# A fused GNN kernel: normalisation moved to the end of the batch, the row for the second layer made on VectorE, and a different order of the first batch

## The chip, the cores and the metric

One core of one Trainium2 chip runs the whole program. Times are device microseconds (us) of that core. The kernel before took 374.67 us, the median of three runs (374.28 to 374.87). Its profiled execution is one of them.

Engine names in the rows: PE is TensorE's matmul, PEld its weight load, DVE is VectorE, ACT is ScalarE, POOL is GpSimd, SP is SyncE, which here only issues DMAs.

## The reference, cut to what matters

Two layers, each with a residual and a layer norm, over 16 batches of 512 nodes with 128 channels.

```
# first layer, for every batch (d = 128)
h      = relu(bn(conv1x1(x)));  h = bn(conv17(h));  x_conv = relu(h + x)
s      = x @ w_se.T + b_se                       # 3 values per node
A      = exp(-|s_n - s_m|^2) * adj
x_nmp  = A @ relu(x @ w_msg.T + b_msg)
r, z   = sigmoid(gates of x_conv, x_nmp, x);  n = tanh(gi_n + r * gh_n)
x      = layernorm(x + (1 - z) * n + z * x)
# second layer, which touches only nodes 0..24 of each batch
for g in 5 groups of nodes:  out_g = gcn(gcn(x[g], adj[g], W1, b1), adj[g], W2, b2)
x      = layernorm(x + sum_g softmax(fusion_w)[g] * out_g)
```

Nodes 25 to 511 get nothing from the second layer, so their second layer norm acts on an already normalised row and is folded into the scale of the first one. The rows of nodes 0 to 24 are also kept, normalised once, in `x1` for the second layer.

## The kernel before, in words

Every engine has its own instruction list, written out by hand, and runs it strictly in order; semaphores join the lists. There is no planner: the order of the calls is the schedule. Each list is a `first()` for batch 0, then a step for each of batches 1 to 15 (`batches`: step 1, a loop that holds steps 2 to 5 and runs three times, steps 14 and 15), then an end for the second layer. Odd and even steps differ, since two batches share one convolution. In step `b` an engine finishes batch `b-1` (gates, candidate, result, layer norm: the calls with `k = -1`) while it prepares `b+1` (distances, messages).

All matmuls in fp32 accuracy are three passes over a high and a low part: ScalarE writes the high part (`x_h`, `am_h`, `t_h`, `n_h`, `c_h`), VectorE subtracts it for the low part (`x_l`, `am_l`, `t_l`, `n_l`, `c_l`), and TensorE waits for both. The 17-tap convolution is computed as five products, `stream(0)` to `stream(4)`, of 15 or 18 matmuls each; two fall in an odd step, three in an even one.

The names that matter here:

- `gates` (lines 989, 991): ScalarE's tanh of `p_r` and `p_z`, the last ScalarE work of a step. `candidate` (995): tanh of `tt`, the first ScalarE work of the next step but for one `x_high` in even steps. `rows_factor` (935): writes `ab`. `mask_high` (1073): writes `am_h`.
- `gate_mid` (1308, 1310), `keep_share` (1317), `result` (1321, 1323), `rows_val` (1253), `mask_low` (1487): VectorE's list of an odd step begins in this order. `result` reads what `candidate` wrote; `rows_val` reads `ab`; `mask_low` reads `am_h` and gives `am_l`.
- `inner` (1267) makes two convolution inputs, `inner_high` (948, ScalarE) and `inner_low` (1272, VectorE) split them, and `stream(1)` on TensorE waits for both. `second_steps` (1276) prepares two other inputs. `rows_left` (1257) writes `left`, which SP copies to `right` (609) for the distances.
- `neighbours_low` (1377) gives `n_l`, for which `dist(q, 1)` on TensorE waits. `moments` (1336 to 1340) ends the statistics of the layer norm, POOL's `powers` (1208 to 1213) turns them into `rs` and `nb`.
- `normalise` on ScalarE (1055, four instructions, and 1058 for `x1`): step `b` normalises batch `b-2`, after `mask_high`. `store` (619) on SP then writes batch `b-2`.
- `load_adj` (565): SP loads the adjacency of batch `b+2` once the masks (`mask`, 1304) of batch `b+1` are done.

```
            def rows_val(n, k):
                after(dve, s_ab, n.pair(k + 1)); after(dve, s_valh, n.pair(k))
                STT(val, p_gh[:], brow[:, 0:1], ab, ALU.add, ALU.mult).then_inc(s_val, 1)
```

`after(engine, semaphore, count)` is a wait of the engine named; `n(k)` is the batch number plus `k`.

Of the kernel before, what the change touches and what calls it, by code (L numbers as in the profile page):

```python
# [90 lines left out]
def gnn_kernel(nc, xT, adjT, consts, vecs, w_rows, b_rows, w_c1, w_c2, w_ih, w_hh, w_msg, b_msg,  # L91
# [8 lines left out]
    with ctx:  # L100
# [13 lines left out]
        half = sb("half", [128, 2]); minus = sb("minus", [128, CH + 1])  # L114
# [51 lines left out]
        yn = sb("yn", [128, CH, D]); st = sb("st", [128, CH, 6]); mv = sb("mv", [128, CH, 2]); base = sb("base", [128, CH + 1]); rs = sb("rs", [128, CH + 1]); nb = sb("nb", [128, CH + 1]); nmr = sb("nmr", [128, CH + 1])  # L166
# [396 lines left out]
        def _(sp):  # L563
# [34 lines left out]
            def step(b, v, n):  # L598

                if static(b, B - 1):  # L600
                    sp.wait_ge(s_cx, PAIRS)
                    sp.dma_start(gw1, g_w1.rearrange("g p h -> p g h")).then_inc(s_gw1d, 16)
                if before(b, B - 2):
                    after(sp, s_ya, n(0))
                    sp.dma_start(xin[:, (v + 3) % 4, :], xT[(b + 3) % B, :, :]).then_inc(s_x[(v + 3) % 4], 16)
                if v % 2 and before(b, B - 2):
                    after(sp, s_left, n.pair(1))
                    for q in range(2):
                        sp.dma_start(full(right[q][64 * q:64 * q + KD, :]), full(left[64 * q + 32:64 * q + 32 + KD, :])).then_inc(s_right[q], 16)
                if not static(b, 1):  # L610
                    store(b - 2, v % 2, n(-1))
# [17 lines left out]
            store(B - 2, 0, B - 1)  # L629
# [296 lines left out]
        def _(act):  # L926
# [70 lines left out]
            def first():  # L997
# [8 lines left out]
                first_conv(o, 1, 0, ring[0])  # L1006
                act.wait_ge(s_w2d[0], 16)
                A(w0_h[:], wc2[:, 0::3, :], ACT.Copy).then_inc(s_whi, 1)
                first_conv(o, 2, 1, ring[1])
# [41 lines left out]
            def normalise(q, n, k, pair=None):  # L1051
# [5 lines left out]
                if pair is not None:  # L1057
                    A(x1[SLOT * q:SLOT * q + GN, pair, :], yn[0:GN, 0, :], ACT.Identity, bias=nb[0:GN, CH:CH + 1],
                      scale=rs[0:GN, CH:CH + 1]).then_inc(s_grow, 1)

            loop_pair = [None]

            def pair_of(b, v, k):

                if isinstance(b, int):
                    return (b + k) // 2
                return loop_pair[0] * 2 + (v + k) // 2
# [7 lines left out]
            def even(b, v, n):  # L1075
                if before(b, B - 2):
                    x_high(v, n, 2)
                candidate(n, -1)
                mask_high(n)
                normalise(0, n, -2, pair_of(b, v, -2))  # L1080
# [10 lines left out]
                gates(n)  # L1091

            def odd(b, v, n):
# [9 lines left out]
                if not static(b, 1):  # L1103
                    normalise(1, n, -2, pair_of(b, v, -2))
                if more:
                    msg_high(0, n, 1)
                else:
                    g_act.combined(act)
                node_rows(n, -1)
                gate_n(n)  # L1110
                if more:
                    inner_high(n)
                neighbours(n)
                if more:
                    middle_high(n)
                    exps(n, 1, 0)
                    first_sum(n, p_outer)
                    outer_high(n)
                    for c in range(1, CH):
                        exps(n, 1, c)  # L1120
                else:
                    act.wait_ge(s_ya, B - 1)
                    for i in EARLY:
                        g_act.channels(act, i)
                    normalise(0, n, -1, PAIRS - 1)
                gates(n)

# [4 lines left out]
            step(1, 1, Fixed(1))  # L1132
            with act.Fori(0, (B - 4) // 4) as i:
                loop_pair[0] = i
                for v in range(2, 6):
                    n = Looped(act, i, v)
                    step(n(0), v, n)
            for b in (B - 2, B - 1):
                step(b, b, Fixed(b))
# [23 lines left out]
        def _(pool):  # L1163
# [39 lines left out]
            def powers(n, k):  # L1203
# [6 lines left out]
                TT(nmr[:, 0:CH], mv[:, :, 0], rs[:, 0:CH], ALU.mult)  # L1210
                TT(nmr[:, CH:CH + 1], mv[:, 0, 0:1], rs[:, CH:CH + 1], ALU.mult).then_inc(s_nmr, 1)
# [31 lines left out]
        def _(dve):  # L1243
# [144 lines left out]
            def first():  # L1388
# [6 lines left out]
                x_low(0, z, 1)  # L1395
# [3 lines left out]
                TT(wrow_l[:], wrow[:], full(wrow_h[:]), ALU.subtract).then_inc(s_w1s, 1)  # L1399
                dve.wait_ge(s_brow, 32); dve.wait_ge(s_cst, 16)  # L1400
# [4 lines left out]
                outer(o)  # L1405
                dve.wait_ge(s_whi, 1)
                TT(w0_l[:], wc2[:, 0::3, :], full(w0_h[:]), ALU.subtract).then_inc(s_wlo, 1)
                outer_low(o)
                rows_val(o, 0)
# [13 lines left out]
                TT(u2[:, 0:G3 - 1, :], wc2[:, 0:TAPS - 2:3, :], wc2[:, 2::3, :], ALU.add).then_inc(s_wsum, 1)  # L1423
                dve.wait_ge(s_prm, 7); dve.wait_ge(s_out[0], 16); dve.wait_ge(s_out[1], 16)
                dve.wait_ge(s_sum[0], 1)
                STT(tiles(cv, 0), both(p_outer, TILE3), prm[:, P_H2:P_H2 + 1], tiles(xpad[:, 0:2], 0), ALU.mult, ALU.add).then_inc(s_w0, 1)
                dve.wait_ge(s_whi, 3)
                TT(w3_l[:], u3, full(w3_h[:]), ALU.subtract).then_inc(s_wlo, 1)
                neighbour_steps_first()
                dve.wait_ge(s_wtap, 1); dve.wait_ge(s_wsum, 3)  # L1430
                TT(u1, u2, wc2[:, 1::3, :], ALU.add).then_inc(s_wsum, 1)
                inner(o)
                dve.wait_ge(s_wsum, 4)
                TT(u2, u2, wc2[:, 1::3, :], ALU.subtract).then_inc(s_wsum, 1)
# [7 lines left out]
                dve.wait_ge(s_sum[3], 1); dve.wait_ge(s_w0, 1); dve.wait_ge(s_w2, 1)  # L1442
                STT(tiles(cv, 0), both(p_outer, TILE3), prm[:, P_N6:P_N6 + 1], tiles(cv, 0), ALU.mult, ALU.add)
                STT(tiles(cv, 1), both(p_outer, TILE3), prm[:, P_N3:P_N3 + 1], tiles(xpad[:, 0:2], 1), ALU.mult, ALU.add)
                STT(tiles(cv, 2), both(p_outer, TILE3), prm[:, P_N23:P_N23 + 1], tiles(cv, 2), ALU.mult, ALU.add).then_inc(s_v, 1)
                for c in range(CH):
                    mask(z, 0, c)
# [5 lines left out]
                msg_sum(z, 1, R_MSG)  # L1453
                dve.wait_ge(s_wgs, 1)
                TT(wg_l[:], wg, full(wg_h[:]), ALU.subtract).then_inc(s_wgs, 1)
                msg_low(1, z, 1)
# [11 lines left out]
                neighbours_low(z)  # L1468
                dve.wait_ge(s_deg, 1)
                CP(dg[:, 0, :], p_gi[0:CC, 0:PAIRS]).then_inc(s_dg, 1)  # L1470
                conv_low(z)
                x_low(0, z, 2)
                x_low(0, z, 3)
# [15 lines left out]
            def even(b, v, n):  # L1489
# [10 lines left out]
                if before(b, B - 2):  # L1500
                    x_low(v, n, 3)
                stats(n, -1)
                msg_low(1, n, 1)
                add_last(n)
                neighbours_low(n)
                moments(n, -1)
                conv_low(n)
                for c in range(CH):
                    mask(n, 1, c)

            def odd(b, v, n):
# [3 lines left out]
                result(n, -1)  # L1515
                if more:
                    rows_val(n, 0)
                if not more:
                    g_dve.columns(dve)
                mask_low(n)  # L1520
                if more:
                    msg_sum(n, 1, R_MSG)
                    neighbour_steps(n)
                    inner(n)
                    rows_left(n, 0)
                    inner_low(n)
                    second_steps(n)
# [10 lines left out]
                if more:  # L1538
                    outer_low(n)
                if more:  # L1540
# [6 lines left out]

            first()
            batches(dve, step)
# [60 lines left out]
```

## Time and profile before

| | |
|---|---|
| median of three runs | 374.67 us |
| profiled execution | 374.28 us |
| span of its trace, first to last instruction | 372.5 us |
| PE busy | 349.0 us, 94% |
| DVE busy | 329.7 us, 89% |
| ACT busy | 235.7 us, 63% |
| POOL busy | 56.8 us, 15% |
| DMA | 30.19 MB, 81 GB/s in the mean |

The trace is read by stretches: the first batch up to about 48 us, then pairs of an odd and an even step of about 40 us each, and from about 333 us the last batch with the second layer. Each line of the timeline gives start and duration in us, the engine, the line, the operation, what it writes and reads, and in brackets how long the engine had been idle and what released it. When two instructions follow each other without a dependence, the next starts some 0.1 us before the one ahead has ended.

### The profile page before, as it was taken

Reading aid. Unit: us, or ns where it says so; the run is one execution under the profiler, and the core shown is the slowest. Engines: PE = TensorE matmul, PEld = TensorE weight load, DVE = VectorE, ACT = ScalarE, POOL = GpSimd, SP = SyncE. Lnnn points to the kernel's source line nnn. Section 1 sums busy time; section 2 is a strip of 40 time slices with the busy share of each in tenths; the row PEclk is TensorE's granted clock in tenths of the full one; section 3 lists DMA queues with packets and bytes.
Section 4 is the critical chain, followed back from the end, with each engine's and each line's share of the span. In section 5 each row is a group of like instructions: output and inputs, shape, how many; then the busy total and the mean of one; then the engine's idle time right before and its main releaser. Section 6 shows DMA issues by size and latency. Waiting matters only on the chain. (4 is left out here: it accounts for less than half of the span.)

```text
span 372.5 us, 6217 instructions
## 1 busy us (share of the span) xinstructions
PE 349.0 (94%) x1851; PEld 297.9 (80%) x1851; DVE 329.7 (89%) x597; ACT 235.7 (63%) x393; POOL 56.8 (15%) x108
## 2 busy tenths in 40 slices
PE   4689998999999999999999999999999999899894
PEld 3577787997799788978899779978897889676673
DVE  3998799999999999998999999999999999996536
ACT  5561374747866594848674886659484863576661
POOL 6000100303020302011020302030202106040013
PEclk9999999999999999999999999999999999999998
DMA  7704140313114121404131302312140412221001
GB/s 229 243 2 126 58 143 11 122 48 122 32 51 150 60 82 40 153 16 141 39 114 55 130 25 79 115 59 82 39 157 12 141 39 62 81 71 32 28 2 50
DMA packets 27339, 30.19 MB, mean 81 GB/s; under 512 B 3098, under 2 KB 16338, under 8 KB 27322
## 3 DMA queue, kind: packets, MB, share of 16 engines
q1 hardware_dynamic: 26860, 29.87, 25.5%
q8 instruction: 8, 0.13, 0.1%
q10 hardware_dynamic: 462, 0.12, 0.1%
q14 instruction: 9, 0.07, 0.1%
HBM read 24.84 MB, written 4.40 MB: 78 GB/s over the span
## 5 line engine op out<-in xcount | busy, mean ns | idle before, releaser
L1208 POOL TENSOR_TENSOR rs<-base,cst 128x5 f32<-128x5 f32 x16 | 23.8, 1486 | 266.4 <-DVE base L1340 266.4
L642 PE MATMUL p_outer<-t_h,w_h 128*128 128x344 f32 x137 | 45.3, 331 | 6.5 <-issue 2.9
L968 ACT ACTIVATE am<-ring 128x512 f32<-128x512 f32 x56 | 32.6, 597 | 29.3 <-PE ring L642 29.2
L1304 DVE TENSOR_TENSOR am<-am,adj 128x512 f32<-128x512 f32 x64 | 43.4, 730 | 2.5 <-ACT am L968 2.5
L642 PE MATMUL p_outer<-t_h,w_l 128*128 128x344 f32 x137 | 44.0, 321 | 0.0
L642 PE MATMUL p_outer<-t_l,w_h 128*128 128x344 f32 x137 | 44.0, 321 | 0.0
L1487 DVE TENSOR_TENSOR am_l<-am,am_h 128x2048 fp32r<-128x2048 f32 x15 | 34.3, 2287 | 2.3 <-ACT am_h L1073 2.3
L642 PEld LDWEIGHTS p_outer<-t_h,w_h 128*128 128x128 f32 x137 | 25.8, 188 | 10.1 <-issue 4.3
L642 PE MATMUL p_middle<-t_h,w_h 128*128 128x344 f32 x95 | 31.2, 328 | 1.5 <-DVE rz L1439 1.5
L981 ACT ACTIVATE n_h<-ring 128x512 fp32r<-128x512 f32 x16 | 9.6, 598 | 35.8 <-PE ring L642 35.7
L642 PE MATMUL p_middle<-t_h,w_l 128*128 128x344 f32 x95 | 30.5, 321 | 0.0
L642 PE MATMUL p_middle<-t_l,w_h 128*128 128x344 f32 x95 | 30.5, 321 | 0.0
L1073 ACT ACTIVATE am_h<-am 128x2048 fp32r<-128x2048 f32 x15 | 28.5, 1901 | 0.0
L642 PE MATMUL ring<-right,left 128*128 128x512 f32 x62 | 25.8, 421 | 2.1 <-DVE n_l L1377 1.4
L1055 ACT ACTIVATE yoo<-yn,nb,rs 128x128 f32<-128x128 f32 x64 | 26.2, 485 | 0.0
L642 PEld LDWEIGHTS p_outer<-t_l,w_h 128*128 128x128 f32 x137 | 25.8, 188 | 0.3
L642 PEld LDWEIGHTS p_outer<-t_h,w_l 128*128 128x128 f32 x137 | 25.9, 189 | 0.0
L642 PE MATMUL ring<-am_h,m_h 128*128 128x512 f32 x60 | 24.3, 405 | 0.3 <-issue 0.3
L642 PE MATMUL ring<-am_h,m_l 128*128 128x512 f32 x60 | 23.5, 391 | 0.0
L642 PE MATMUL ring<-am_l,m_h 128*128 128x512 f32 x60 | 23.4, 390 | 0.0
L642 PEld LDWEIGHTS p_middle<-t_h,w_h 128*128 128x128 f32 x95 | 17.9, 189 | 1.8 <-issue 1.7
L642 PEld LDWEIGHTS ring<-right,left 128*128 128x128 f32 x62 | 11.5, 187 | 8.6 <-issue 5.1
(346 smaller groups left out, 959.6 us busy)
## 6 DMA issues: line engine op xcount, KB each, us to landing
adj<-adjT SPq DMA_DIRECT2D x64, 256.0 KB, 3.2
xpad<-xT SPq DMA_DIRECT2D x17, 256.0 KB, 2.8
out<-yoo SPq DMA_DIRECT2D x16, 256.0 KB, 2.3
wc<-w_c SPq DMA_DIRECT2D x2, 384.0 KB, 4.6
right<-left SPq DMA_DIRECT2D x15, 48.0 KB
wraw<-g_w SPq DMA_DIRECT2D x1, 640.0 KB
wc<-g_w SPq DMA_DIRECT2D x1, 640.0 KB, 4.4
wraw<-w_ih SPq DMA_DIRECT2D x1, 384.0 KB, 5.7
```

The costliest lines, as they stand in the source:

```text
L642: return nc.tensor.matmul(out_, w, x, start=start, stop=stop, skip_group_check=True)
L968: A(am[:, c, :], R_D[c][:], ACT.Exp).then_inc(s_e[c], 1)
L981: A(n_h[:], R_NMP[:], ACT.Copy).then_inc(s_nh, 1)
L1055: last = A(yo[q][:, c, :], yn[:, c, :], ACT.Identity, bias=nb[:, c:c + 1], scale=rs[:, c:c + 1])
L1073: A(am_h[:], am[:], ACT.Copy).then_inc(s_amh, 1)
L1208: TT(rs[:], base[:], cst[:, C_MH:C_MH + CH + 1], ALU.pow).then_inc(s_rs, 1)
L1304: TT(am[:, c, :], am[:, c, :], adj[:, c, :], ALU.mult).then_inc(s_am[c], 1)
L1487: TT(am_l[:], am[:], full(am_h[:]), ALU.subtract).then_inc(s_aml, 1)
```

## The change

Six things are edited.

1. ScalarE's `normalise` of batch `b-1` now stands at the end of step `b`, behind `gates`; it was that of batch `b-2`, in the middle of step `b`. Its fifth instruction, the copy of 25 rows to `x1`, goes.
2. VectorE writes `x1` instead, one instruction per step, with the existing `normalise` of VectorE: in even steps behind `conv_low`, in odd steps behind `outer_low`.
3. SP stores batch `b-1` in step `b`, still ahead of the loads of the adjacency.
4. POOL's `powers` has one instruction less.
5. VectorE's steps are reordered: even, `x_low(3)` and `moments` now both stand between `add_last` and `neighbours_low`; odd, `rows_val` ahead of `result`, and `second_steps`, `inner_low`, `rows_left` in this order.
6. The first batch is reordered on ScalarE (second `first_conv` ahead of `w0_h`) and on VectorE.

```
 SP, step
-                if not static(b, 1):
-                    store(b - 2, v % 2, n(-1))
+                store(b - 1, (v + 1) % 2, n(0))
 ScalarE, first
                 first_conv(o, 1, 0, ring[0])
+                first_conv(o, 2, 1, ring[1])
                 act.wait_ge(s_w2d[0], 16)
                 A(w0_h[:], wc2[:, 0::3, :], ACT.Copy).then_inc(s_whi, 1)
-                first_conv(o, 2, 1, ring[1])
 ScalarE, normalise
                 last.then_inc(s_yo, 1)
-                if pair is not None:
-                    A(x1[SLOT * q:SLOT * q + GN, pair, :], yn[0:GN, 0, :], ACT.Identity, bias=nb[0:GN, CH:CH + 1],
-                      scale=rs[0:GN, CH:CH + 1]).then_inc(s_grow, 1)
 ScalarE, even
                 mask_high(n)
-                normalise(0, n, -2, pair_of(b, v, -2))
                 msg_high(1, n, 1)
...
                 gates(n)
+                normalise(1, n, -1)
 ScalarE, odd
                     rows_high(n, 0)
-                if not static(b, 1):
-                    normalise(1, n, -2, pair_of(b, v, -2))
-                if more:
                     msg_high(0, n, 1)
...
-                    normalise(0, n, -1, PAIRS - 1)
+                    normalise(0, n, -1)
                 gates(n)
+                if more:
+                    normalise(0, n, -1)
 POOL, powers
-                TT(nmr[:, 0:CH], mv[:, :, 0], rs[:, 0:CH], ALU.mult)
-                TT(nmr[:, CH:CH + 1], mv[:, 0, 0:1], rs[:, CH:CH + 1], ALU.mult).then_inc(s_nmr, 1)
+                TT(nmr[:], mv[:, :, 0], rs[:, 0:CH], ALU.mult).then_inc(s_nmr, 1)
 VectorE, first
                 x_low(0, z, 0)
-                x_low(0, z, 1)
                 dve.wait_ge(s_wrowd, 16); dve.wait_ge(s_zero, 2)
...
                 TT(wrow_l[:], wrow[:], full(wrow_h[:]), ALU.subtract).then_inc(s_w1s, 1)
+                x_low(0, z, 1)
...
-                outer(o)
                 dve.wait_ge(s_whi, 1)
                 TT(w0_l[:], wc2[:, 0::3, :], full(w0_h[:]), ALU.subtract).then_inc(s_wlo, 1)
+                outer(o)
+                rows_val(o, 0)
                 outer_low(o)
-                rows_val(o, 0)
...
 (further down in first: neighbour_steps_first, u1, w3_l, inner, u2 and mask(z, 0, 0), mask(z, 0, 1)
  now stand ahead of the instruction that raises s_w0; mask(z, 0, 2), mask(z, 0, 3), sel1 and msg_sum
  ahead of the three that raise s_v; x_low(0, z, 2) and x_low(0, z, 3) ahead of msg_low)
 VectorE, even
                 add_first(n)
-                if before(b, B - 2):
-                    x_low(v, n, 3)
                 stats(n, -1)
                 msg_low(1, n, 1)
                 add_last(n)
+                moments(n, -1)
+                if before(b, B - 2):
+                    x_low(v, n, 3)
                 neighbours_low(n)
-                moments(n, -1)
                 conv_low(n)
+                normalise(1, n, -1, pair_of(b, v))
 VectorE, odd
                 keep_share(v, n, -1)
+                if more:
+                    rows_val(n, 0)
                 result(n, -1)
-                if more:
-                    rows_val(n, 0)
...
                     inner(n)
+                    second_steps(n)
+                    inner_low(n)
                     rows_left(n, 0)
-                    inner_low(n)
-                    second_steps(n)
...
                     outer_low(n)
+                normalise(0, n, -1, pair_of(b, v))
```

The VectorE function that now serves all batches:

```
            def normalise(q, n, k, pair):
                after(dve, s_mv, n(k + 1)); after(dve, s_rs, n(k + 1))
                TS(x1[SLOT * q:SLOT * q + GN, pair, :], yn[0:GN, 0, :], mv[0:GN, 0, 0:1], rs[0:GN, CH:CH + 1],
                   ALU.subtract, ALU.mult).then_inc(s_grow, 1)
```

## Rows read from the trace of the kernel before

**Rows 1.** Busy time by windows: start and end, length, busy us (instructions) by engine, clock.

```profile
core 0: us, PE busy (x) PEld busy (x) DVE busy (x) ACT busy (x) POOL busy (x), PEclk, DMA share, GB/s
13.00:25.00 12.00, 11.28 (x75) 10.62 (x76) 11.90 (x17) 6.81 (x11) 0.00 (x0) 1.00 0.35 134
...
228.00:248.00 20.00, 19.67 (x108) 17.31 (x107) 19.22 (x36) 12.78 (x22) 2.09 (x4) 1.00 0.24 79
```

**Rows 2.** Waits of PE over the span: total us, times, longest.

```profile
PE p_outer L642 <- issue: 2.9, 7, 1.0
...
PE ring L642 <- DVE n_l L1377: 1.4, 4, 0.4
```

**Rows 3.** Timeline of ACT: end of an even step, then an odd step.

```profile
210.81 0.69 ACT L991 ACTIVATE rz<-p_z,prm 128x512 f32<-128x512 f32 x1 [0.71 <-PE p_z L642]
211.59 0.72 ACT L995 ACTIVATE gtn<-gtn,vec 128x512 f32<-128x512 f32 x1
212.22 0.76 ACT L935 ACTIVATE rows<-p_gh,rowb,cst 128x512 f32<-128x512 f32 x1
...
216.53 1.64 ACT L1055 ACTIVATE yoo<-yn,nb,rs 128x128 f32<-128x128 f32 x4
```

**Rows 4.** Timeline of DVE in the same odd step.

```profile
212.34 0.69 DVE L1321 SCALAR_TENSOR_TENSOR yy<-rz,gtn 128x512 f32<-128x512 f32 x1
...
214.81 2.29 DVE L1487 TENSOR_TENSOR am_l<-am,am_h 128x2048 fp32r<-128x2048 f32 x1 [0.33 <-ACT am_h L1073]
...
221.13 0.90 DVE L1272 TENSOR_TENSOR t_l<-yy,t_h 128x712 fp32r<-128x712 f32 x1 [0.53 <-ACT t_h L948]
221.94 1.26 DVE L1276 TENSOR_TENSOR he<-he 128x1068 f32<-128x1068 f32 x1
...
229.35 2.50 DVE L1304 TENSOR_TENSOR am<-am,adj 128x512 f32<-128x512 f32 x4
```

**Rows 5.** Timeline of PE: first matmul of `stream(1)` in that step.

```profile
222.13 0.40 PE L642 MATMUL p_outer<-t_h,w_h 128*128 128x344 f32 x1 [0.32 <-issue]
```

**Rows 6.** Timeline of ACT: begin of the even step that follows.

```profile
232.09 0.64 ACT L931 ACTIVATE x_h<-xpad 128x512 fp32r<-128x512 f32 x1
```

**Rows 7.** Timeline of DVE in that even step.

```profile
233.79 0.69 DVE L1249 TENSOR_TENSOR x_l<-xpad,x_h 128x512 fp32r<-128x512 f32 x1
...
245.12 0.68 DVE L1377 TENSOR_TENSOR n_l<-ring,n_h 128x512 fp32r<-128x512 f32 x1
245.72 0.37 DVE L1336 BATCH_NORM_AGGREGATE mv<-st 128x2 f32<-128x6 f32 x4
```

**Rows 8.** Timeline of SP, issues of an odd step.

```profile
208.04 2.57 SPq L565 DMA_DIRECT2D adj<-adjT  x4
...
220.62 1.54 SPq L609 DMA_DIRECT2D right<-left  x2
```

**Rows 9.** Group of the page: operation, count, busy us, mean ns, idle before.

```profile
L1208 POOL TENSOR_TENSOR rs<-base,cst 128x5 f32<-128x5 f32 x16 | 23.8, 1486 | 266.4 <-DVE base L1340 266.4
```

**Rows 10.** Timeline of DVE in the first batch.

```profile
6.24 0.26 DVE L1397 CAST wrow_h<-wrow 128x192 fp32r<-128x192 f32 x1
...
15.98 0.69 DVE L1293 TENSOR_TENSOR mt<-p_z,bmsg 128x512 f32<-128x512 f32 x1
...
24.88 0.96 DVE L1436 TENSOR_TENSOR w_l<-gtn,w_h 128x768 fp32r<-128x768 f32 x1
...
33.77 1.36 DVE L1455 TENSOR_TENSOR wg_l<-wraw,wg_h 128x1152 fp32r<-128x1152 f32 x1
...
38.83 0.60 DVE L1459 TENSOR_TENSOR ac<-p_gi,cst 106x424 f32<-106x424 f32 x1 [3.09 <-PE p_gi L642]
```

**Rows 11.** Timeline of ACT in the first batch: `ab`.

```profile
12.03 0.76 ACT L1013 ACTIVATE rows<-p_gh,rowb,cst 128x512 f32<-128x512 f32 x1
```

**Rows 12.** Timeline of PE in the first batch: `stream(0)`, `stream(2)`, neighbour product.

```profile
13.16 0.40 PE L642 MATMUL p_outer<-t_h,w_h 128*128 128x344 f32 x1 [2.77 <-DVE t_l L1285]
...
30.36 0.32 PE L642 MATMUL p_outer<-t_h,w_h 128*128 128x344 f32 x1
...
33.97 1.10 PE L642 MATMUL ring<-am,yn 128*128 128x512 f32 x2 [0.60 <-issue]
```

More of the change, by code:

```diff
@@ L1049, in first, with normalise @@
                 gates(z)
-            def normalise(q, n, k, pair=None):
+            def normalise(q, n, k):
                 after(act, s_nb, n(k + 1)); after(act, s_rs, n(k + 1))
@@ L1091, in even @@
                 gates(n)
+                normalise(1, n, -1)
             def odd(b, v, n):
@@ L1131, in _ @@
             first()
[L1132 to L1139, printed above, removed]
+            batches(act, step)
             last = Fixed(B)
@@ L1423, in first @@
                 TT(u2[:, 0:G3 - 1, :], wc2[:, 0:TAPS - 2:3, :], wc2[:, 2::3, :], ALU.add).then_inc(s_wsum, 1)
+                neighbour_steps_first()
+                dve.wait_ge(s_wtap, 1); dve.wait_ge(s_wsum, 3)
+                TT(u1, u2, wc2[:, 1::3, :], ALU.add).then_inc(s_wsum, 1)
+                dve.wait_ge(s_whi, 3)
+                TT(w3_l[:], u3, full(w3_h[:]), ALU.subtract).then_inc(s_wlo, 1)
+                inner(o)
+                dve.wait_ge(s_wsum, 4)
+                TT(u2, u2, wc2[:, 1::3, :], ALU.subtract).then_inc(s_wsum, 1)
+                mask(z, 0, 0)
+                mask(z, 0, 1)
                 dve.wait_ge(s_prm, 7); dve.wait_ge(s_out[0], 16); dve.wait_ge(s_out[1], 16)
@@ L1441, in first @@
                 TT(w2_l[:], u2, full(w2_h[:]), ALU.subtract).then_inc(s_wlo, 1)
[L1442 to L1447, printed above, removed]
+                mask(z, 0, 2)
+                mask(z, 0, 3)
                 for h in range(2):
@@ L1453, in first @@
                 msg_sum(z, 1, R_MSG)
+                dve.wait_ge(s_sum[3], 1); dve.wait_ge(s_w0, 1); dve.wait_ge(s_w2, 1)
+                STT(tiles(cv, 0), both(p_outer, TILE3), prm[:, P_N6:P_N6 + 1], tiles(cv, 0), ALU.mult, ALU.add)
+                STT(tiles(cv, 1), both(p_outer, TILE3), prm[:, P_N3:P_N3 + 1], tiles(xpad[:, 0:2], 1), ALU.mult, ALU.add)
+                STT(tiles(cv, 2), both(p_outer, TILE3), prm[:, P_N23:P_N23 + 1], tiles(cv, 2), ALU.mult, ALU.add).then_inc(s_v, 1)
                 dve.wait_ge(s_wgs, 1)
                 TT(wg_l[:], wg, full(wg_h[:]), ALU.subtract).then_inc(s_wgs, 1)
+                x_low(0, z, 2)
+                x_low(0, z, 3)
                 msg_low(1, z, 1)
@@ L1504, in even @@
                 add_last(n)
+                moments(n, -1)
+                if before(b, B - 2):
+                    x_low(v, n, 3)
                 neighbours_low(n)
-                moments(n, -1)
                 conv_low(n)
+                normalise(1, n, -1, pair_of(b, v))
                 for c in range(CH):
@@ L1524, in odd @@
                     inner(n)
+                    second_steps(n)
+                    inner_low(n)
                     rows_left(n, 0)
-                    inner_low(n)
-                    second_steps(n)
                 else:
@@ L1539, in odd @@
                     outer_low(n)
+                normalise(0, n, -1, pair_of(b, v))
                 if more:
@@ L1546, in step, with pair_of @@
                 (odd if v % 2 else even)(b, v, n)
-            first()
-            batches(dve, step)
+            loop_pair = [None]
+            def pair_of(b, v):
+                if isinstance(b, int):
+                    return (b - 1) // 2
+                return loop_pair[0] * 2 + (v - 1) // 2
+            first()
+            step(1, 1, Fixed(1))
+            with dve.Fori(0, (B - 4) // 4) as i:
+                loop_pair[0] = i
+                for v in range(2, 6):
+                    n = Looped(dve, i, v)
+                    step(n(0), v, n)
+            for b in (B - 2, B - 1):
+                step(b, b, Fixed(b))
             last = Fixed(B)
```

51 lines of the change are left out of this document (13 added, 38 removed).

## The prediction

> **What bounds the kernel now.** I read the windows first, then TensorE's waits, then the timelines of one odd and one even step. In the loop TensorE is busy 19.67 of 20 us and VectorE 19.22 of 20 [rows 1]: neither has room, and ScalarE (12.78) and GpSimd (2.09) do. The list of waits then says where TensorE still stands: once per odd step at the start of `stream(1)` (2.9 us in 7 times), and in even steps at `dist(q, 1)` for `n_l` (1.4 us in 4 times) [rows 2]. The timelines show what lies behind these. In the odd step `inner_low` runs from 221.13 to 222.03 [rows 4], and `stream(1)` starts at 222.13 [rows 5], so `t_l` is what it waits for; the 0.32 "issue" is this wait. In the even step `n_l` ends at 245.80 [rows 7]. Both low parts come out of a VectorE list without holes, so what delays that list ahead of `t_l` or `n_l` delays TensorE by the same amount, and with it the whole step. In the first batch TensorE waits 2.77 us for VectorE at `stream(0)` [rows 12], and VectorE is busy 11.90 of 12 us [rows 1].
>
> **Odd steps.** ScalarE's `normalise` (four instructions, 1.64 us together, [rows 3]) moves behind `gates`, which is directly ahead of `candidate`. There is no hole there: the second tanh ends at 211.50 and `candidate` starts at 211.59 [rows 3]. With 0.1 us of overlap on either side, `normalise` runs from 211.4 to 213.05 and `candidate` starts at 212.95, 1.35 later. `rows_factor` follows and ends at 212.22 + 0.76 + 1.35 = 214.33. VectorE has `rows_val` ahead of `result` now, and that needs `ab` of `rows_factor`: it starts at 214.35, where `result` started at 212.34 [rows 4]. Then come `rows_val` (0.6 net of overlap, as a 128x512 operation, [rows 4]), the two dependent halves of `result` (0.8 and 0.65), and `mask_low` at 216.4 instead of 214.81: 1.6 later. `am_h` is not the last here (it ended at about 214.8 and moves by 1.35 to 216.15). The neighbour product of TensorE still finds `am_l` (end about 218.7, product from some 3 us before 222.13). Behind `mask_low` the order to `inner` is the same. Between `inner` and `inner_low` VectorE had `rows_left` and a wait of 0.53 for ScalarE's `t_h` [rows 4]; now it has `second_steps` (1.26, about 1.15 net), which fills the same time. So the removed stall of 0.53 brings `t_l` 0.1 at most, and `t_l` is 1.5 late. `stream(1)` follows it one to one: +1.5 us. The bounds of this step are 0 (if the 1.35 were absorbed) and 1.9 (1.64 plus the hand-overs); the rows leave no absorber between 211.5 and 222.1, so I take 1.5. It holds for steps 3 to 13: 6 x 1.5 = 9.0 us. The two waits of ScalarE's `normalise` are met: `moments` ends 6 us before, and GpSimd's power takes 1.49 in the mean [rows 9].
>
> **Even steps.** Here `x_high(2)` and `candidate` stand behind `gates`. `x_high(2)` started at 232.09 [rows 6] and starts 1.55 later, ending at 234.28; VectorE's `x_low(2)` ran at 233.79 [rows 7] and slips by 0.5, `result` behind it by 0.55. From there to `n_l` the list has no hole, and `moments` now stand ahead of `n_l`: four instructions of 0.37 together [rows 7] and two small ones, an estimate of 0.6 in all. (`x_low(3)` stays ahead of `n_l`, only its place changes.) So `n_l` is 1.15 to 1.2 later, and `dist(q, 1)` with it. Bounds: 0.4 (the four alone) and 1.6. Steps 2 to 12: 6 x 1.2 = 7.2 us. Step 14 has no `x_high`, and no second pair of gates presses: 0.4, between 0 and 1.2.
>
> **First batch.** `x_low(1)` goes behind `wrow_h` and `wrow_l`. `wrow_h` ran at 6.24 [rows 10], so `x_low(1)` starts at about 6.8 instead of 5.6, the second convolution and the second `first_conv` follow, and VectorE's `second_steps` is 0.8 late. `rows_val` now stands ahead of `outer_low` and waits for `ab`, which ScalarE starts only 0.7 behind its `outer_high` (`ab` at 12.03, [rows 11]): a hole of 1.5 us on VectorE. `stream(0)` starts at about 16.05 instead of 13.16 [rows 12], and VectorE reaches `msg_sum` at 18.2 instead of 15.98 [rows 10]. The instruction that raises `s_w0`, for which `stream(3)` waits, comes behind the operations up to 24.88 and two masks (half of the 2.50 in [rows 4]): 18.2 + (24.88 - 15.98) - 0.6 + 1.25 = 27.75, done at 28.4. `stream(3)` and `stream(1)` (2.9 each, from 30.36 to the last matmul ahead of 33.97, [rows 12]) end at 34.3. The three that raise `s_v`, for which `stream(2)` waits, now close the part up to `wg_l`: 18.2 + (33.77 - 15.98) = 36.0 [rows 10]. `stream(2)` starts at 36.1 instead of 30.36; from there to VectorE's `ac` it was 38.83 - 30.36 = 8.47, of which 0.6 was a wait that goes [rows 12]: `ac` at 44.0, +5.1. Two `x_low`, 1.2 us, were moved from behind this point into VectorE's hole of 3.09 [rows 10], so step 1 starts its VectorE part between 3.9 and 5.1 late. Step 1 has no `normalise` ahead of its `candidate`. I take 4.5, from 0 (everything hidden) to 6.
>
> **What is costed at nothing.** SP: the store waits for `normalise` at 213.05 and holds the four loads of the adjacency, issued at 208.04 [rows 8], for 5 us; the masks that use them run at 229.35 [rows 4], 13 us later, so this cover is thick. The load of `x` behind them slips likewise and is used 15 us later. `right` is issued when `left` is there, at 220.62 [rows 8]; `rows_left` moves behind `second_steps` and `inner_low` and ends at about 224.15, and `dist(q, 0)` comes at 222.13 + 1.5 + 2.9 = 226.5. That is 2.35 us behind the first issue; the rows show no landing, so this is 0, or up to 1 us per odd step. VectorE's new `x1` write, between the 0.1 of one small statistic and the 0.69 of a full operation, taken as 0.3: in odd steps it lies ahead of `first_sums`, which wait for `stream(2)`, now 1.5 later; in even steps ahead of the masks, which wait for a TensorE that is 1.2 later. GpSimd's instruction less: off the path, its engine is busy 2.09 of 20 [rows 1]. The end of the program: nothing, within 1 us either way; the copy that leaves ScalarE there is a fourth of 1.64 at most.
>
> The granted clock stays at 1.00 from 13 to 25 us, behind TensorE's wait of 2.77 us [rows 1, 12]; that wait grows to some 5.6. By the Trainium skill, TensorE: Matmul & The Clock Gate, section Why this matters for your kernels, long idle gaps between bursts of matmuls put the array back to its lower clock. If that happens, `stream(0)` takes 5.8 instead of 2.9 at 1.2 GHz, before a wait for `s_w0` that hides most of it; between 0 and 2.9, taken as 0.
>
> **The sum.** 9.0 + 7.2 + 0.4 + 4.5 = 21.1 us on the profiled execution's 374.28 (span 372.5 and 1.8 around it): 395.4. The median of the runs is 0.4 higher, so I say 395.5.
>
> **Rivals.** First, ScalarE's delay doesn't reach TensorE, because some slack ahead of `t_l` takes it; then only `moments` (6 x 0.6 and 0.4) and the first batch (4.5) are left: 383. For it speaks that ScalarE is idle a third of the time; against it, that none of this idle time lies ahead of `candidate` in odd steps. 0.14. Second, dearer: `dist(q, 0)` waits for `right` too (7 x 1) or the clock falls in the first batch: 402. 0.12. Third, faster: `normalise` has left the middle of the step, where ScalarE also makes `m_h` and `t_h`, and VectorE's stall of 0.53 goes; if the two steady waits were due to these, they would vanish, 374.3 - 2.9 - 1.4 = 370. It would decide if `normalise` ended before 211.59, thus began before 209.9, but the tanh ahead of it ends at 211.50. 0.06. Fourth, slack on all sides and no difference: 0.03.
>
> **Chances and range.** The forecast 0.65, the rivals as said. Slower by over 0.2% is 0.91, within it 0.03, faster 0.06; 0.2%, 0.75 us, is what runs of this kernel can tell. The range goes from the first rival to the second, 383 to 402, and leaves out the last two and the edges.
>
> **What would show it.** In the trace after: four `yoo` instructions between the second tanh and `candidate`; in odd steps `rows_val` with some 2 us of idle time ahead of it, released by ScalarE's `rows`; TensorE waiting about 2 us at each `stream(1)` and 1.5 us at `dist(q, 1)`; a pair of steps some 2.7 us longer; `stream(2)` of the first batch at about 36 us. The forecast is wrong if `candidate` starts within 0.3 us of the tanh in odd steps, if `stream(1)` waits under 1 us, or if the first batch is no later at 48 us than before.

## The result, and the profile after

The kernel after takes 396.61 us, the median of four runs (395.34 to 398.51), against 374.48 us for the kernel before in the same comparison: a ratio of 1.0594, with a 95% interval of 1.055 to 1.0638. It is slower by about 22 us. Its profiled execution took 397.28 us with a span of 395.5, 23.0 more than the 372.5 of before.

To see where these 23.0 us came in, I cut both spans where TensorE starts a step and compare the lengths, in us. An odd step starts with its first matmul `p_gh<-x_h,wrow_h`, an even one with the first `p_outer<-t_h,w_h` behind the gates' last `p_z<-n_h,wg_l`.

| stretch | before | after | difference | predicted |
|---|---|---|---|---|
| up to the start of step 1 | 48.55 | 54.76 | +6.21 | |
| step 1 | 21.20 | 20.93 | -0.27 | 4.5 with the first batch |
| odd steps 3 to 13 | 20.34 each | 22.03 each, step 5 22.93 | +11.01 | 9.0 |
| even steps 2 to 12 | 20.10 and 19.81 in turn | 21.06 and 20.86 in turn | +6.01 | 7.2 |
| from step 14 to the end | 60.93 | 60.96 | +0.03 | 0.4 |
| sum | | | 22.99 | 21.1 |

First ScalarE in an odd step of after, which answers [rows 3]; the timeline's columns are start, duration, engine, line, operation, and idle time with its releaser:

```profile
226.72 0.69 ACT L989 ACTIVATE rz<-p_z,prm 128x512 f32<-128x512 f32 x1 [0.71 <-PE p_z L640]
227.31 1.64 ACT L1053 ACTIVATE yoo<-yn,nb,rs 128x128 f32<-128x128 f32 x4
228.85 0.71 ACT L993 ACTIVATE gtn<-gtn,vec 128x512 f32<-128x512 f32 x1
229.46 0.76 ACT L933 ACTIVATE rows<-p_gh,rowb,cst 128x512 f32<-128x512 f32 x1
...
237.42 0.80 ACT L946 ACTIVATE t_h<-yy 128x712 fp32r<-128x712 f32 x1 [0.50 <-DVE yy L1245]
```

The four `yoo` of `normalise` stand between the second tanh and `candidate`. Counted from the step's start (210.62 before, 226.53 after), `candidate` moves from 0.97 to 2.32: 1.35 later. Now VectorE in the same step, which answers [rows 4]:

```profile
230.26 0.75 DVE L1231 SCALAR_TENSOR_TENSOR rows<-p_gh,brow,rows 128x512 f32<-128x512 f32 x1 [2.12 <-ACT rows L933]
230.93 0.68 DVE L1299 SCALAR_TENSOR_TENSOR yy<-rz,gtn 128x512 f32<-128x512 f32 x1
...
232.31 2.28 DVE L1467 TENSOR_TENSOR am_l<-am,am_h 128x2048 fp32r<-128x2048 f32 x1
...
236.27 1.12 DVE L1245 SCALAR_TENSOR_TENSOR yy<-he 128x712 f32<-128x712 f32 x1
237.49 1.27 DVE L1254 TENSOR_TENSOR he<-he 128x1068 f32<-128x1068 f32 x1
238.68 0.89 DVE L1250 TENSOR_TENSOR t_l<-yy,t_h 128x712 fp32r<-128x712 f32 x1
239.49 0.74 DVE L1235 SCALAR_TENSOR_TENSOR left<-val_h,cst,rows 128x512 fp32r<-128x512 f32 x1
```

The hole (idle time) of 2.12 us ahead of `rows_val` is the cost of ScalarE's new order as VectorE sees it. From there the list has no hole: `mask_low` is 1.59 later in the step than before, `inner` 1.57, `t_l` 1.64. TensorE hands this on one to one; the first matmul of `stream(1)` ([rows 5]) stood 11.51 us into the step and stands at 13.15, with an idle time of 1.40:

```profile
239.68 0.40 PE L640 MATMUL p_outer<-t_h,w_h 128*128 128x344 f32 x1 [1.40 <-issue]
```

The even step that follows, VectorE, answers [rows 7]:

```profile
251.88 0.69 DVE L1227 TENSOR_TENSOR x_l<-xpad,x_h 128x512 fp32r<-128x512 f32 x1 [0.42 <-ACT x_h L929]
...
262.66 0.38 DVE L1314 BATCH_NORM_AGGREGATE mv<-st 128x2 f32<-128x6 f32 x4
...
263.81 0.68 DVE L1355 TENSOR_TENSOR n_l<-ring,n_h 128x512 fp32r<-128x512 f32 x1
...
265.66 0.34 DVE L1324 TENSOR_SCALAR x<-yn,mv,rs 25x128 f32 x1
```

`x_low(2)` has a hole of 0.42, `moments` stand ahead of `n_l`, and `n_l` comes 15.27 us into the step instead of 14.16. The last line is the new `x1` write. TensorE's waits over the whole span (total, times, longest) answer [rows 2]: 2.9 and 1.4 have become 12.3 and 5.2, and a third one is new, for `right`:

```profile
PE p_outer L640 <- issue: 12.3, 8, 2.9
PE ring L640 <- DVE n_l L1355: 5.2, 7, 0.9
...
PE ring L640 <- DMA right<-left: 0.6, 1, 0.6
```

Last the first batch, which answers [rows 10, 12]: VectorE, then TensorE.

```profile
6.95 0.31 DVE L1374 CAST wrow_h<-wrow 128x192 fp32r<-128x192 f32 x1 [1.20 <-DMA wrow<-w_rows]
...
7.59 0.68 DVE L1227 TENSOR_TENSOR x_l<-xpad,x_h 128x512 fp32r<-128x512 f32 x1
...
15.59 0.75 DVE L1231 SCALAR_TENSOR_TENSOR rows<-p_gh,brow,rows 128x512 f32<-128x512 f32 x1 [1.53 <-ACT rows L1011]
...
19.35 0.69 DVE L1271 TENSOR_TENSOR mt<-p_z,bmsg 128x512 f32<-128x512 f32 x1
...
28.86 0.68 DVE L1414 SCALAR_TENSOR_TENSOR rz<-p_outer,prm,xpad 128x342 f32<-128x342 f32 x1
...
45.06 0.60 DVE L1441 TENSOR_TENSOR ac<-p_gi,cst 106x424 f32<-106x424 f32 x1 [4.80 <-PE p_gi L640]
```

```profile
8.98 0.63 PE L640 MATMUL ring<-x_l,wc_h 128*128 128x512 f32 x1
...
10.26 0.63 PE L640 MATMUL p_gh<-x_l,wrow_h 128*128 128x512 f32 x1
...
17.25 0.39 PE L640 MATMUL p_outer<-t_h,w_h 128*128 128x344 f32 x1 [2.95 <-issue]
...
18.09 0.49 PE L640 MATMUL p_outer<-t_l,w_h 128*128 128x344 f32 x1
...
37.33 0.39 PE L640 MATMUL p_outer<-t_h,w_h 128*128 128x344 f32 x1 [1.66 <-DVE rz L1433]
```

The hole of 1.5 us at `rows_val` is there (1.53). But `x_low(1)` starts at 7.59, not at 6.8: `wrow_h` waits 1.20 us for the load of `wrow`. Every landmark behind it is 1.1 to 1.3 us later than forecast, the last of them `ac`: 45.06 against 44.0.

### The profile page after: what moved, and what is told of

It is laid out like the page before. It is cut to its first block and busy times, and to the rows that moved or that the text cites. A ratio compares the mean times of both kernels' runs of the same rounds, so it can differ in the third digit from the quotient of the medians.

```text
span 395.5 us, 6216 instructions
## 1 busy us (share of the span) xinstructions
PE 355.2 (90%) x1851; PEld 301.7 (76%) x1851; DVE 333.6 (84%) x612; ACT 230.1 (58%) x378; POOL 53.4 (14%) x92
## 5 line engine op out<-in xcount | busy, mean ns | idle before, releaser
L640 PE MATMUL p_outer<-t_h,w_h 128*128 128x344 f32 x137 | 46.1, 337 | 16.8 <-issue 12.3
L1187 POOL TENSOR_TENSOR rs<-base,cst 128x5 f32<-128x5 f32 x16 | 22.6, 1414 | 284.0 <-DVE base L1318 284.0
L640 PEld LDWEIGHTS p_outer<-t_h,w_h 128*128 128x128 f32 x137 | 26.3, 192 | 20.8 <-issue 19.5
L640 PE MATMUL ring<-am_l,m_h 128*128 128x512 f32 x60 | 23.4, 390 | 0.0
L962 ACT ACTIVATE m_h<-mt 128x512 fp32r<-128x512 f32 x14 | 8.9, 633 | 21.9 <-DVE mt L1271 21.9
```

The costliest lines, as they stand in the source:

```text
L640: return nc.tensor.matmul(out_, w, x, start=start, stop=stop, skip_group_check=True)
L962: A(m_h[p][:], mt[:], ACT.Relu).then_inc(s_mh, 1)
L1187: TT(rs[:], base[:], cst[:, C_MH:C_MH + CH + 1], ALU.pow).then_inc(s_rs, 1)
```

## The experiments

My theory was the prediction's: `normalise` ahead of `candidate` and `moments` ahead of `n_l` lengthen the steps, and the first batch its own part. The rivals stand with each run. Every experiment but the last four is the kernel after with one part undone, so its time stands against 396.61.

**ScalarE's `normalise` back in the middle of the step** (batch `b-2`, with the store of that batch; `x1` stays on VectorE).

```
 ScalarE, even
                 mask_high(n)
+                normalise(0, n, -2)
...
                 gates(n)
-                normalise(1, n, -1)
 ScalarE, odd
+                if not static(b, 1):
+                    normalise(1, n, -2)
...
                 gates(n)
-                if more:
-                    normalise(0, n, -1)
```

> The changed kernel with one part undone: ScalarE's normalise stands in the middle of the step again, for batch b-2, and the store follows it; x1 stays on VectorE. Theory (normalise ahead of candidate is what makes odd steps 1.7 us and even steps 0.5 us longer): odd steps come to about 20.5 us, VectorE waits for ab under 1 us instead of 2.1, even steps to about 20.5; some 386 us, 11 below the changed kernel. Rival (the reordering on VectorE is what costs, ScalarE has slack): odd steps stay near 22, under 3 us gained, 394.

Measured 385.36 us (383.04 to 386.38), ratio to before 1.0252 [1.0197, 1.0307]. Odd steps are 20.70 long (step 5 21.81), even ones 20.52 and 20.23. ScalarE and VectorE in an odd step of this kernel:

```profile
219.53 0.69 ACT L991 ACTIVATE rz<-p_z,prm 128x512 f32<-128x512 f32 x1 [0.71 <-PE p_z L642]
220.31 0.73 ACT L995 ACTIVATE gtn<-gtn,vec 128x512 f32<-128x512 f32 x1
...
221.73 0.75 DVE L1234 SCALAR_TENSOR_TENSOR rows<-p_gh,brow,rows 128x512 f32<-128x512 f32 x1 [0.78 <-ACT rows L935]
```

`candidate` is directly behind the tanh again, and the hole at `rows_val` shrinks from 2.12 to 0.78. The place of `normalise` costs 1.33 us per odd step and about 0.6 per even one, half of the whole loss.

**`moments` behind `n_l` in even steps.**

```
-                moments(n, -1)
                 if before(b, B - 2):
                     x_low(v, n, 3)
                 neighbours_low(n)
+                moments(n, -1)
```

> The changed kernel with moments behind neighbours_low again in even steps (x_low(3) stays directly ahead of neighbours_low). Theory (n_l is on TensorE's path and moments ahead of it cost their own 0.55 to 0.6): each of 6 even steps 0.6 shorter and 0.4 in step 14, 4 us gained, 392.6. Rival (the wait at dist(q, 1) comes from x_high and candidate alone, another wait takes the place): 0 to 1 us gained.

Measured 392.52 us (390.94 to 393.45), ratio 1.0455 [1.0414, 1.0496]. Even steps are 20.47 and 20.32 long, 0.57 less in the mean; odd ones stay at 22.0 (step 5: 23.4). So `moments` are the other half of an even step's loss. A new line stands in the list of waits, to which I come back at the end of this section:

```profile
DVE x L1324 <- POOL rs L1187: 8.9, 7, 1.4
```

**The first batch of before**, on ScalarE and VectorE (the diff is the part `first` of the change, reversed).

> The changed kernel with the first batch in the order of the kernel before on ScalarE and VectorE. Theory (the first batch costs 5.9 us and nothing of it is paid back later): step 1 begins at about 48.6 us of the trace, the whole 390.7. Rival (the steps behind it, with VectorE full, take part of it back): under 4 us gained, 393 or more.

Measured 391.94 us (391.24 to 395.28), ratio 1.044 [1.0391, 1.0489]. Step 1 starts at 48.63, where it started before, and is 21.90 long instead of 20.93: it gives back 1.0 of the 6.1 us gained. The steps up to 13 are as in after. The profiled execution is the 395.28: its end from step 14 took 64.2 us instead of 60.9, with a granted clock of 0.64 and 0.68 in two stretches of 5 us (378.5 to 388.5) in which it is 1.00 in after; the other four executions took 391.2 to 392.0.

**`rows_val` behind `result` in odd steps.**

```
-                if more:
-                    rows_val(n, 0)
                 result(n, -1)
+                if more:
+                    rows_val(n, 0)
```

> The changed kernel with rows_val behind result again in odd steps. Theory (candidate's delay on ScalarE is what holds VectorE; with result first VectorE waits 1.4 us for candidate instead of 2.1 for ab, and mask_low then for am_h): mask_low 0.25 us earlier per odd step, 1 to 2 us gained, 395. Rival (the order is the cause, since result alone would not have to wait for ab): VectorE's wait goes, 1.5 us per odd step, 9 us gained, 387.5.

Measured 394.61 us (393.74 to 395.38), ratio 1.0519 [1.0481, 1.0558]; odd steps 21.76, 0.26 less. VectorE in an odd step:

```profile
227.65 0.69 DVE L1299 SCALAR_TENSOR_TENSOR yy<-rz,gtn 128x512 f32<-128x512 f32 x1 [1.46 <-ACT gtn L993]
...
230.12 2.29 DVE L1467 TENSOR_TENSOR am_l<-am,am_h 128x2048 fp32r<-128x2048 f32 x1 [0.34 <-ACT am_h L1060]
```

Without `rows_val` in front, VectorE waits for `candidate` itself, and a second time for `am_h`. The rival, that this order is the cause, falls: it is worth 0.26 of the 1.69, and the hole belongs to ScalarE's delay.

**`rows_left`, `inner_low`, `second_steps` in the order of before.**

```
-                    second_steps(n)
-                    inner_low(n)
                     rows_left(n, 0)
+                    inner_low(n)
+                    second_steps(n)
```

> The changed kernel with rows_left, inner_low, second_steps in the order of the kernel before. Theory (second_steps, 1.2 us, is longer than ScalarE's conversion of t_h, so inner_low starts 0.45 us after t_h is there; and left is too late for dist(q, 0) in step 5): odd steps about 0.4 us shorter, the wait of 0.65 for right in step 5 gone; 3 to 3.5 us gained, 393.3. Rival (the new order only fills VectorE's stall and is neutral): under 1 us.

Measured 393.07 us (391.13 to 395.34), ratio 1.0474 [1.0415, 1.0533]. Odd steps are 21.58 long, 0.45 less, and step 5 with them: TensorE's wait for `right` is gone from the list. VectorE:

```profile
234.70 0.75 DVE L1235 SCALAR_TENSOR_TENSOR left<-val_h,cst,rows 128x512 fp32r<-128x512 f32 x1
235.65 0.90 DVE L1250 TENSOR_TENSOR t_l<-yy,t_h 128x712 fp32r<-128x712 f32 x1 [0.20 <-ACT t_h L946]
```

A short operation (0.75) and a wait of 0.20 bring `t_l` 11.74 us into the step; the long one (1.27) that fills the wait completely brought it at 12.15.

**`x_low(1)` of the first batch ahead of `wrow_h`.**

```
                 x_low(0, z, 0)
+                x_low(0, z, 1)
...
-                x_low(0, z, 1)
```

> The changed kernel with x_low(1) of the first batch ahead of wrow_h again. Theory (a third of the first batch's 5 to 6 us comes from the second convolution being late): the second first_conv 1 to 2 us earlier, step 1 begins 1.5 to 2 us earlier, 395. Rival (s_w0 and s_v, raised late in VectorE's list, hide it, since TensorE waits for them anyway): step 1 begins as late as before, 396.5. Clock: if the matmuls of the second convolution come without a pause, the granted clock is 1.00 from about 11 us and stays there.

Measured 395.61 us (393.96 to 396.08), ratio 1.0526 [1.0475, 1.0577]. Step 1 starts at 53.11, 1.65 earlier than in after; the times of the whole overlap, since step 5 is 0.65 longer here (a longer wait for `right`). What I expected of the clock missed: it rose at 10.3 us and fell again at 13.8, while TensorE stood idle for 3.94 us. TensorE and the granted clock (the number behind the POOL column) of 13 to 21 us, first this kernel:

```profile
13.00:21.00 8.00, 5.45 (x20) 5.44 (x21) 7.01 (x10) 3.33 (x6) 0.00 (x0) 0.57 0.55 208
```

then the kernel after:

```profile
13.00:21.00 8.00, 5.05 (x22) 4.79 (x21) 6.37 (x10) 3.93 (x6) 0.00 (x0) 0.80 0.52 196
```

The lower level of the clock held longer here (0.57 against 0.80 in the mean), and yet from `x_low(1)` (5.9) to step 1 it is 47.2 us, as in after (54.76 - 7.59 = 47.17). So the first batch, in this order, follows `x_low(1)` and not the clock. Most of its 6.2 us is left, and lies in the rest of the order.

**SP: the loads of the adjacency ahead of the store.**

```
-                store(b - 1, (v + 1) % 2, n(0))
...
+                store(b - 1, (v + 1) % 2, n(0))
```

> The changed kernel with the store behind the loads of the adjacency. Theory (the loads and the load of x have enough room, only ScalarE's waits for x of 1.0 to 1.6 us in even steps go, which lie off the path): within 1 us of the changed kernel, 396.6. Rival (the store that holds SP's queue costs part of the even steps' 1.0 us): 3 us or more gained.

Measured 395.99 us (395.6 to 396.56), ratio 1.0547 [1.0499, 1.0596]: no difference from after. A line of ScalarE's waits in after, then the same line here:

```profile
ACT x_h L929 <- DMA xpad<-xT: 7.5, 7, 1.6
```

```profile
ACT x_h L929 <- DMA xpad<-xT: 0.5, 2, 0.3
```

The load of `x`, queued behind the store, did come late for ScalarE in every even step, up to 1.6 us; taking 7 us of this wait away is worth nothing that shows.

**Everything undone at once but `x1` on VectorE** (and the place of `x_low(3)` ahead of `n_l`): the edits above but the last two, together.

> All the moves that cost time put back at once (ScalarE's normalise to the middle of the step, moments behind n_l, the first batch, rows_val behind result, rows_left and second_steps): of the change, x1 on VectorE and the place of x_low(3) are left. Theory: the cost of the change is the sum of its moves on VectorE and ScalarE, and x1's write of 0.33 us stands where VectorE would wait anyway; then the kernel comes back to the time of before, 374 to 376 us (odd steps 20.3 to 20.6, even 19.8 to 20.1, step 1 starting at 48.6). Rival: VectorE is the bound and pays for x1 in full, 15 writes of 0.33 us, 5 us in all: 379.5, with 0.33 in every step.

Measured 379.38 us (377.81 to 381.03), ratio 1.0148 [1.0123, 1.0173]. The total is the rival's, the steps are neither's: even ones 19.99 and 19.70, a little shorter than before, odd ones 21.1, 0.75 longer. VectorE at the end of an even step:

```profile
249.00 1.22 DVE L1362 SCALAR_TENSOR_TENSOR c_l<-rz,c_h 128x1024 fp32r<-128x1024 f32 x1
251.47 0.34 DVE L1327 TENSOR_SCALAR x<-yn,mv,rs 25x128 f32 x1 [1.26 <-POOL rs L1190]
251.84 0.69 DVE L1285 TENSOR_TENSOR am<-am,adj 128x512 f32<-128x512 f32 x1
```

The `x1` write needs `rs` of GpSimd, which needs `moments`. With `moments` behind `n_l`, GpSimd is not done, VectorE stands 1.26 us, and the masks and the gates of the next odd step come late. That is the line that the second experiment had shown: there its time came out of the hole ahead of `rows_val`, for VectorE's waits for `ab` fell from 13.6 us to 7.6 in seven times, and the odd steps stayed as long. To test this, I moved only that write.

**The same with the `x1` write of even steps behind the masks.**

```
-                normalise(1, n, -1, pair_of(b, v))
                 for c in range(CH):
                     mask(n, 1, c)
+                normalise(1, n, -1, pair_of(b, v))
```

> The kernel of e8_x1_only with one more edit: in even steps VectorE's x1 write goes behind the four masks, 2.5 us later. Theory: what e8 costs (0.75 us per odd step) is VectorE's wait of 1.26 for GpSimd's power ahead of the x1 write of the even step, which holds the masks and through them the gates; behind the masks the power is there, the wait shrinks to under 0.3, and odd steps come back to 20.3 to 20.6: about 375.5, between 374.5 and 377. Rival: the writes themselves cost VectorE's time, wherever they stand: 378.5 to 380, odd steps at 21.0.

Measured 373.68 us (373.54 to 375.77), ratio 0.9958 [0.9904, 1.0011], 0.8 below the range that I expected. Odd steps are 20.4 long again; of VectorE's waits for `rs` one is left:

```profile
DVE x L1327 <- POOL rs L1190: 1.4, 1, 1.4
```

The wait was the price. The write of 0.34 us itself is not free, though: it stands ahead of the odd step's VectorE list, and that list gets it back at `t_l`. `inner` ends 0.38 later in the step than in before, but ScalarE, rid of its own copy to `x1` (0.49 us in before), starts `t_h` only 0.05 later, and the wait of 0.53 us in [rows 4] has become 0.20:

```profile
220.93 0.90 DVE L1253 TENSOR_TENSOR t_l<-yy,t_h 128x712 fp32r<-128x712 f32 x1 [0.20 <-ACT t_h L948]
```

**The kernel before with its two steady waits taken away.** [rows 2] name them: `t_l` in odd steps waits for ScalarE, `n_l` in even ones stands behind `x_low(3)`.

```
 ScalarE, odd
-                gate_n(n)
                 if more:
                     inner_high(n)
+                gate_n(n)
 VectorE, even
-                if before(b, B - 2):
-                    x_low(v, n, 3)
                 stats(n, -1)
...
                 moments(n, -1)
+                if before(b, B - 2):
+                    x_low(v, n, 3)
```

> The kernel before with two moves: gate_n behind inner_high on ScalarE in odd steps (t_h then starts when yy ends, 0.35 us earlier), and x_low(3) behind moments on VectorE in even steps (n_l 0.6 us earlier, and conv_low waits for c_h there anyway). Theory (stream(1) and dist(q, 1) follow t_l and n_l one to one, down to TensorE's own pace): odd steps 0.35 to 0.45, even steps 0.25 to 0.5 shorter, 4.5 us gained on the kernel before, 370. Rival (VectorE, busy 19.2 of 20, is the bound itself, and the waits only move): under 1 us, 374.

Measured 369.55 us (369.24 to 373.04), ratio 0.988 [0.9832, 0.9928]: it beats both kernels. Odd steps go from 20.34 to 20.05, even ones from 20.10 and 19.81 to 19.50 and 19.43. Two of TensorE's waits in it, and VectorE's wait ahead of `t_l`, which was 0.53 in [rows 4]:

```profile
PE p_outer L642 <- issue: 1.0, 1, 1.0
...
PE ring L642 <- DVE n_l L1377: 0.3, 1, 0.3
```

```profile
217.98 0.90 DVE L1272 TENSOR_TENSOR t_l<-yy,t_h 128x712 fp32r<-128x712 f32 x1 [0.20 <-ACT t_h L948]
```

**The last two in one kernel.**

> f1_two_waits and e9_x1_behind in one kernel: gate_n behind inner_high, x_low(3) behind moments, and x1 on VectorE behind the masks of the even step. Theory: TensorE has no steady wait left in f1, so x1's move can only cost: VectorE's 0.33 us per step where its list has no hole, up to 4 us, 369.5 to 373. Rival: ScalarE, rid of the x1 write (0.49 us), gets t_h out earlier, and the gain of e9 (about 1 us) adds to that of f1: 368.5.

Measured 371.45 us (370.96 to 371.6), ratio 0.9898 [0.9868, 0.9927]. Even steps stay at 19.5 and 19.4, odd ones are 20.38 instead of 20.05, the 0.33 of one write. The rival, that the gains add, falls: `gate_n` behind `inner_high` had already brought the wait ahead of `t_l` down to 0.20, so nothing gives the write back. The other write of a pair of steps, behind `outer_low`, costs nothing that shows.

## Why the prediction was right, and where it was not

The time (395.5 against 396.6), the direction and the two causes in the steps came as forecast; single terms did not, and the total owes some of its fit to errors that cancel: odd steps came 2.0 and the first batch 1.4 above their terms, even steps 1.2 and step 14 with the end 0.4 below. The last addition has a slip as well: 395.4 and 0.4 are 395.8.

- **Odd steps, 1.5 forecast, 1.69 measured in five of six.** `candidate` 1.35 later, `rows_val` released by `ab` behind some 2 us of idle time, `mask_low` 1.6 later: each is there (1.35, 2.12, 1.59). Behind them two steps failed, and their errors nearly cancel, so that 1.5 came so close by luck. First, "the rows leave no absorber": ScalarE was one. In before it began `t_h` directly behind `gate_n`, at 220.30, though VectorE's `yy` had ended at 219.93:

```profile
219.73 0.68 ACT L985 ACTIVATE gtn<-p_gh,prm 128x512 f32<-128x512 f32 x1
220.30 0.80 ACT L948 ACTIVATE t_h<-yy 128x712 fp32r<-128x712 f32 x1
```

```profile
218.79 1.14 DVE L1267 SCALAR_TENSOR_TENSOR yy<-he 128x712 f32<-128x712 f32 x1
```

  In after ScalarE waits 0.50 for `yy`, and `t_h` comes only 1.21 later in the step, where `inner` comes 1.57 later. Second, `second_steps` does not fill "the same time" as the stall that it replaced: `t_h` ended at 238.22, and `t_l` stood behind `second_steps` until 238.68, 1.64 later in the step. The fifth experiment put the old order back: `t_l` 1.23 later than in before, odd steps 1.24 longer, and 0.45 gained. "The neighbour product of TensorE still finds `am_l`" is so (it ended at 234.59), but the product starts 0.54 later in the step, released by `msg_sum`'s `mt`. That costs nothing, as `stream(1)` behind it waits for `t_l`; it takes its part of the 2 us of idle time that I named for that place, of which 1.40 are there.
- **`right`, costed at nothing with up to 1 us per odd step.** It is 0 in all of them but step 5, the last of the loop's first turn, which is 0.9 longer. SP's issue and TensorE's first matmul on it, in step 5:

```profile
153.40 1.57 SPq L609 DMA_DIRECT2D right<-left  x2
```

```profile
156.58 0.50 PE L640 MATMUL ring<-right,left 128*128 128x512 f32 x1 [0.65 <-DMA right<-left]
```

  In the other odd steps `right` is there in time, and in the order of before always. So the cover was as thin as the prediction said, and it broke in one step of six, for a reason given below; the second rival (402: this wait in every odd step, or the clock) had both mechanisms and not their price.
- **Even steps, 1.2 forecast, 1.0 measured.** `n_l` slips 1.11 into the step, 0.51 of it at `x_low(2)` and the rest by `moments`; I had 1.15 to 1.2. `dist(q, 1)` slips by the same 1.11, but the next step starts only 1.0 later, and I took the upper end for the whole step. The wait of 1.5 us at `dist(q, 1)` that I named as a sign is not there: it is 0.92, since a second idle time of 0.28 ahead of the neighbour product takes its part. The experiments on `normalise` and on `moments` gain 0.6 and 0.57 here.
- **First batch with step 1, 4.5 forecast, 5.94 measured.** The hole of 1.5 and the distances behind it are right within 0.2; three steps failed. First, `x_low(1)` was to start at 6.8 as if `wrow` landed at its old time. Moved behind `wrow_h`, it depends on that landing, and in the profiled executions of five more kernels with this order it starts at 6.48, 6.71, 6.74, 7.12 and 7.66, in after at 7.59, which is 0.8 of the miss; step 1 starts 47.17 to 47.25 later in each of them. Second, `second_steps` was to be 0.8 late on VectorE; it starts at 10.89 instead of 8.89, and without the 0.8 of the load it would be 1.2 late: another 0.4. Only with the earliest landing, 6.48, do the 5.1 forecast for `ac` come out (step 1 at 53.70, 5.15 later than before). Third, of the 5.1 I let 0.6 be given back in step 1; it gave back 0.27.
- **The clock, costed at nothing.** It fell, as the dearer bound assumed, for a part of `stream(0)`. TensorE's idle time ahead of that, 2.77 us in before, was to grow to some 5.6; it is 2.95, since the matmuls ahead of it came later too. In before the clock rose to 2.4 GHz at 8.05 us and stayed there over the idle time of 2.77 us. In after it rose at 14.4, when the matmuls of 8.4 to 14.3 were through (each 0.63 us at 1.2 GHz, 0.39 in before from 8.2 us), and fell back to 1.2 GHz at 17.8, behind the idle time of 2.95 us; `stream(0)` then issued a matmul every 0.29 us instead of every 0.16 and took 4.45 us instead of 2.9. By the Trainium skill, TensorE: Matmul & The Clock Gate, section Why this matters for your kernels, long idle gaps take the array to its lower clock; the trace agrees. The price on the path is 0, as chosen, because `stream(3)` waits for VectorE's `rz` behind it (2.03 us at 29.68). The seven kernels with this first batch (one of them with `x_low(1)` ahead) bear it out: their granted clock from 13 to 25 us is 0.72 in three of them and 0.86 in four, and step 1 starts 47.2 us behind `x_low(1)` in all.
- **SP.** The loads of the adjacency, issued 2.58 us ahead of the step's start in [rows 8], are now issued 3.18 behind it: 5.8 us later (forecast 5), and nobody waits for them. That the load of `x` behind them is safe because it is "used 15 us later" was wrong: ScalarE waits for it. It is off the path.
- **Step 14 and the end** cost 0.03, not 0.4.
- **The first rival** (slack on ScalarE's side takes the delay, 383) falls with the first experiment, though ScalarE's slack took some 0.4 of it per odd step; the **third** (the two steady waits go, 370) was wrong on this change, and two edits of the kernel before that do take these waits away reach just that time.

The parts don't add up: undone one by one they give 11.3, 4.1, 4.7, 2.0 and 3.5 us, 25.6 in all, and undone together only 17.2. Of the 22.1 us lost, the 5 us that are left are VectorE's wait for GpSimd, which `moments` ahead of `n_l` had avoided. The change thus pays 0.57 per even step for `moments`, for an `x1` write that doesn't wait; behind the masks it doesn't wait either.

Why `right` came late in step 5 alone can be read off the traces. Inside the loop an instruction-load queue (the trace's "q8 instruction") moves packets of 16 KB in the first turn only. In the seven kernels with `rows_left` behind `inner_low`, one of them starts 1.06 to 1.23 us behind SP's issue of `right` in step 5; of the 13 landings recorded for its first copy, 12 then come by 2.2 us behind the issue, as all 13 do in every other odd step, and one comes at 3.1 to 3.8 (in after 3.13, at 156.53, and the matmul starts at 156.58). In the six kernels with `rows_left` in its old place the packet starts 2.6 to 3.5 us behind the issue, and no landing is late. So the later issue moved the copy onto that packet, in each of the thirteen profiled executions.

What stays open: how the packet holds the copy up, which is argued from the times alone, and which of the gains overlap, since the parts exceed the loss of 22.1 by 3.5.

## What to carry to other kernels

On a saturated in-order engine, a moved operation costs what the first wait behind it says: look what its neighbour in the list was released by, on the engine that it is moved on and on the one that reads it. A small write that needs another engine's result brings that wait with it, or not, by its place alone: put it where the result has long been there, price its wait first, and then its duration, which is paid too unless a later wait gives it back. The two steady waits of this kernel were taken away by moving what stood ahead of the producer, `gate_n` and `x_low(3)`; filling one with a longer operation made it worse.

## What the runs showed that I had not expected

- TensorE's granted clock kept 1.00 over an idle time of 2.77 us in before, and fell behind one of 2.95 us in after and in one of 3.94 us in the `x_low(1)` experiment. The lower level cost TensorE 1.5 us in `stream(0)` of after, and the kernel nothing that shows. At the end of the program it does cost: with the same work there, the end took 3.3 us more in the profiled execution of the first-batch experiment than in after.
- GpSimd's power, with its hand-overs, takes 2.4 us from the end of `moments` (249.08) to the `x1` write that it releases (251.47) in the kernel with `x1` alone; 1.94 of them are the operation itself, which takes 1.62 us there in the mean and 1.41 in after.
- One small load of the start (`wrow`) landed between 5.9 and 7.5 us in executions of kernels that issue it alike, and the order of after made the whole kernel follow it.
- An instruction-load packet of 16 KB in the microseconds of the copy went with one landing of a 48 KB copy from `left` to `right` that came 1.0 to 1.7 us late, in seven profiled executions of seven.
